# The next batch's first three scores and half a block of values, issued among the last three lifts of the batch before

**Profile.** One profiled execution on the slowest core, in us unless ns is written; L12 is line 12 of the kernel. 1 busy time (PEld: TensorE's weight loads), 2 busy tenths in 40 slices (PEclk: granted clock), 3 DMA queues, 4 the chain that ended last, 5 costly groups with the idle time before them and its releaser, 6 DMA issues.

```text
span 836.6 us, 18749 instructions
## 1 busy us (share of the span) xinstructions
PE 769.3 (92%) x7260; PEld 251.7 (30%) x7260; DVE 736.5 (88%) x1337; ACT 670.4 (80%) x1293; POOL 312.6 (37%) x423
## 2 busy tenths in 40 slices
PE   4299999999999999999999999999999999999991
PEld 3133233322323332332333223332233333233330
DVE  2298998899988999899988999889998899899991
ACT  1289898888978887888878888788897888798881
POOL 3024513433515246154332454253361534522133
PEclk9699999999999999999999999999999999999996
DMA  9896597258982588756983569815888458853100
GB/s 248 200 286 119 201 238 192 72 98 237 231 213 62 148 179 233 186 114 199 176 198 122 114 216 260 206 50 95 236 225 213 96 149 160 230 155 58 16 20 21
DMA packets 195726, 135.39 MB, mean 162 GB/s; under 512 B 177488, under 2 KB 177488, under 8 KB 195632
## 3 DMA queue, kind: packets, MB, share of 16 engines
q1 hardware_dynamic: 192800, 131.65, 63.7%
q10 hardware_dynamic: 2832, 2.49, 1.6%
HBM read 87.79 MB, written 9.36 MB: 116 GB/s over the span
## 4 chain that ended last, share of the span: by engine, by line
PE 69%; DVE 22%; ACT 2%; DMA 2%; issue 2%; ACTq 1%; POOL 1%; POOLq 0%; DVEq 0%
PE z L560 33%; PE numer L592 29%; DVE z L864 18%; PE misc L495 3%; ACT probs L775 2%; PE misc L535 2%; PE misc L501 1%; DMA w_val<-in_L_gnn_kernel 1%; PE misc L488 1%; DVE vs L889 1%; ACTq L228 1%; DVE nwt L891 1%; DMA other_st<-parts_dram 1%; PE z L495 1%; DVE norm L807 0%
## 5 line engine op out<-in xcount | busy, mean ns | idle before, releaser
L864 DVE SCALAR_TENSOR_TENSOR z<-z,maskT 128x512 f32<-128x512 f32 (+1 forms) x1152 | 696.0, 676 | 63.0 <-PE z L560 62.0
L775 ACT ACTIVATE probs<-z 128x512 f32<-128x512 f32 (+1 forms) x1152 | 623.2, 591 | 130.6 <-PE z L560 112.7
L560 PE MATMUL z<-self_st,other_st 64*128 64x512 f16 (+1 forms) x2304 | 413.1, 381 | 36.1 <-DVE z L864 15.0
L592 PE MATMUL numer<-probs,vals 128*32 128x256 f32 (+1 forms) x4608 | 359.6, 388 | 0.6
L560 PEld LDWEIGHTS z<-self_st,other_st 64*128 64x128 f16 x2304 | 113.6, 93 | 357.4 <-ACT probs L775 207.3
L369 POOL TENSOR_SCALAR mask<-edges 128x1500 int16<-128x1500 f32 x96 | 138.6, 1444 | 42.4 <-DMA edges<-in_adj 35.3
L592 PEld LDWEIGHTS numer<-probs,vals 128*32 128x32 f32 x4608 | 93.9, 108 | 159.1 <-ACT probs L775 83.7
L403 POOL TENSOR_TENSOR sums<-sums,rden 128x256 f32<-128x256 f32 x24 | 14.9, 622 | 308.9 <-DVE rden L875 308.9
L422 POOL TENSOR_SCALAR mean<-mean 128x4 f32<-128x4 f32 x24 | 5.5, 228 | 126.7 <-DVE mean L878 126.7
L394 POOL TENSOR_TENSOR part<-proj,part 128x512 f16<-128x512 f32 x21 | 23.8, 1158 | 0.0
L495 PE MATMUL misc<-xT,w_proj 128*128 128x512 f32 (+1 forms) x56 | 23.7, 525 | 0.0
(11 more groups left out here) (64 smaller groups left out, 218.8 us busy)
## 6 DMA issues: line engine op xcount, KB each, us to landing
edges<-in_adj SPq DMA_DIRECT2D x88, 750.0 KB, 6.0
parts_dram<-part SPq DMA_DIRECT2D x14, 384.0 KB, 4.6
self_st<-parts_dram SPq DMA_DIRECT2D x56, 96.0 KB, 3.3
other_st<-parts_dram SPq DMA_DIRECT2D x56, 96.0 KB, 4.0
edges<-in_adj SPq DMA_DIRECT2D x8, 468.8 KB
x_sb<-in_x SPq DMA_DIRECT2D x8, 352.0 KB
out<-cent SPq DMA_DIRECT2D x8, 352.0 KB
maskT<-mask SPq DMA_TRANSPOSE x96, 4.2
```

The source lines that it names most:

```text
L560: return nc.tensor.matmul(z[:, v % BUFS, 0:WIDTH[st]], other_st[par][rows, h // RG, c * P:(c + 1) * P], self_st[par][rows, h // RG, st * W ...
L592: m = nc.tensor.matmul(numer[h * OW:(h + 1) * OW, cols], vals[par][:, c, h, :], probs[:, g % PROBS, h, cols], start=c == 0 and half == 0, ...
L775: nc.scalar.activation(slot, bank, ACT.Exp, scale=LOW).then_inc(expd, 1)
L864: nc.vector.scalar_tensor_tensor(bank, bank, FLOOR, maskT[(par + st) % 2][:, c, 0:WIDTH[st]], ALU.max, ALU.mult).then_inc(masked, 1)
```

**Starting point.**

| what | before |
|---|---|
| median of 3 runs | 839.91 us (839.79 to 840.04) |
| the profiled execution's own time | 838.31 us |
| its span | 836.6 us |
| PE busy | 769.3 us, 92% |
| DVE busy | 736.5 us, 88% |
| ACT busy | 670.4 us, 80% |
| mean granted TensorE clock | 0.973 |
| chain that ended last: PE, DVE, ACT | 69%, 22%, 2% |

**Task.**

```python
feats   = einsum('bnf,hfo->bhno', x, kernel)                 # B, N, F = 8, 1500, 64
f_self  = einsum('bnf,hfd->hbnd', x, attention_kernel)       # H, OUT, ATT = 4, 16, 16
f_other = einsum('bnf,hfd->hbdn', x, attention_kernel_2)
scores  = einsum('hbnd,hbdm->hbnm', f_self, f_other)
masked  = a_h * scores
masked  = where(masked >= 0, masked, 0.2 * masked) / sqrt(16)
masked  = masked + where(a_h == 0, -1e9, 0)
attn    = softmax(masked) * (a_h != 0)
out     = relu(einsum('bhnm,bhmo->bhno', attn, feats) + bias)
result  = layernorm(x + out)
```

**Change tried.** A new semaphore `early` counts scores that are issued ahead of the branch. While the last three lifts of a batch are issued, one score of the next batch (units 0, 1, 2) goes in front of each, and the first half of the values of the batch's last block but one goes in front of the third score. The next batch's first group then leaves these out. In the first batch the three scores stand after the load of its stacked operands and in front of the branch. VectorE, in the small body, waits on `early` for units 0 to 2 and on `scored` for the rest; the wait for the next batch's stacked operands moves in front of the last three lifts. The path for large scores computes all its scores behind the branch as before.

```diff
+EARLY = 3
...
             def large_scores(b, par):
                 sp.wait_ge(stacks_in, at(b, 16 * STACK_DMAS, 16 * STACK_DMAS))
+                sp.wait_ge(early, at(b, EARLY, EARLY))
...
+            def early_score(v, b, par):
+
+                pe.wait_ge(expd, at(b, VB, v + 1))
+                scores(v, par, True).then_inc(early, 1)
...
                 else:
                     pe.sem_inc(big_scored, MAXIMA)
                     pe.sem_inc(big_turned, 1)
+                    pe.sem_inc(scored, EARLY)
...
-                            score(v, b, par, large)
+                            if large or v >= EARLY:
+                                score(v, b, par, large)
...
-                        elif not first:
+                        elif not first and n + i > 0:
                             values(GB + g, b - 1, 1 - par, i)
-                for k in range(LB - LIFT_LAG, LB):
-                    lift(k, b, par, large)
+                if not last:
+                    pe.wait_ge(stacks_in, at(b, 16 * STACK_DMAS, 32 * STACK_DMAS))
+                for k in range(LIFT_LAG):
+                    if not last:
+                        if k == 2:
+                            values(GB - VALUES_LAG, b, par, 0)
+                        early_score(k, b + 1, 1 - par)
+                    lift(LB - LIFT_LAG + k, b, par, large)
...
             def batch(b, par, first=False, last=False):
-                pe.wait_ge(stacks_in, at(b, 16 * STACK_DMAS, 16 * STACK_DMAS))
+                if first:
+                    pe.wait_ge(stacks_in, 16 * STACK_DMAS)
+                    for k in range(EARLY):
+                        early_score(k, 0, 0)
                 pe.wait_ge(safe_ready, at(b, 1, 1))
                 small = pe.value_load(safe[par][0:1, 0:1], min_val=0, max_val=1)
...
-            def relu_mask(v, b, par):
+            def relu_mask(v, b, par, large):
...
-                dve.wait_ge(scored, at(b, VB, v + 1))
+                if v < EARLY and not large:
+                    dve.wait_ge(early, at(b, EARLY, v + 1))
+                else:
+                    dve.wait_ge(scored, at(b, VB, v + 1))
```

More of the change, by code:

```diff
@@ L177, in gat_layer @@
         scored = sem("scored")
+        early = sem("early")
         masked = sem("masked")
@@ L918, in units @@
                 for v in range(VB):
-                    relu_mask(v, b, par)
+                    relu_mask(v, b, par, large)
                     if v - PREP_LAG in PREP_AT[VALS_ROUNDS:] and not last:
```

**Effect.** The kernel now needs 1.7% less time.

The changed kernel takes 825.74 us (median of 4 runs, 823.84 to 827.62) against 839.85 us before: a ratio of 0.9833, 95% interval 0.9810 to 0.9856, so 14.1 us or 1.7% less. The profiled execution took 825.92 us against 838.31 us, and its 12.4 us are taken apart here.

The account below looks back on a forecast made before the run. TensorE and VectorE were taken as nearly full inside batches, the remaining time lying at seven draining boundaries. Boundaries 5.6, clock 1.3 and start 1.2 sum to 8.1 us of 839.9, giving 831.8 us, range 828 to 836.5.

Parts of the forecast that it names:

- VectorE's own branch: At batch boundaries: VectorE has a branch of its own, shown by no row, estimated at TensorE's 0.81 us plus up to 0.2.
- 5.6 us for seven: Seven batch boundaries: VectorE's gap falls from 1.73 to about 0.9 us, 0.8 us each, 5.6 us in all.
- the lead should hold through the batch: Behind each boundary: as TensorE and VectorE are advanced together, the time gained should last through the batch; no separate size.
- TensorE's branch alone: At batch boundaries: what goes is VectorE's wait for TensorE's branch, behind which TensorE stands 0.81 us after the last lift.
- The clock: Where it falls behind boundaries: first masks no longer wait for slow matmuls; about half of 0.9 us back at perhaps three, 1.3 us.
- The way named to end on the other side: TensorE's branch 0.3 us later, longer idling, clock falls at all seven boundaries, 0.9 us each: near 842 us; slower 0.05.
- The start: First batch: with scores ahead of the branch, about 1.2 us go of the 1.38 us of issue after the stacks land.

**Why the prediction was right in direction and too small.**

The prediction was 831.8 us in a range of 828 to 836.5; the kernel took 825.74 us, against 839.85 before. The direction and the place were right: the time lay at the seven boundaries between batches, in VectorE's wait for the first scores of the next batch. That is the main cause of the gain. From the start of the old batch's last mask to that of the new batch's first one VectorE took 2.33 us (in front of the fourth batch, as the times below) and now takes 0.56, its pace inside a stage. A batch at full clock takes 96.86 us in place of 98.07, so 1.2 us remain of it. With the early values alone and the scores behind the branch, the wait stayed (2.34 us) and the kernel took 840.89 us; so the scores are what the gain needs.

**The step that failed: VectorE's own branch.** The prediction put it at "TensorE's 0.81 us plus up to 0.2" and let VectorE's gap fall only "from 1.73 to about 0.9 us: 0.8 us for a boundary, 5.6 us for seven". The gap fell to nothing, and seven boundaries gave about 8.4 us (1.2 each at full clock). The trace before already held the answer, not in the rows of the views but in the records of the two sequencers, here at the first boundary (us from the span's start):

```
                         flag load starts   branch ends   engine's work around it
before  VectorE                    130.93        131.61   old masks until 132.50, first new mask 134.22
        TensorE                    132.66        133.42   last lift 132.56, first new score 133.74
after   VectorE                    129.78        130.46   masks without a pause, first new one 131.26
        TensorE                    131.40        132.14   next score 132.60
```

VectorE loads its flag and branches while its masks still run; TensorE reaches its own load only with the last lift, which waits for the last mask, and so pays in full. It is the same at all seven boundaries: VectorE's load starts 1.57 us ahead of the end of the last old mask, in both kernels, and TensorE's 0.16 us behind that end before the change and 0.05 us behind it after. One engine's price was carried over to another that pays none. How far VectorE's branch is hidden has a limit: with its flag load done twice a gap of 0.11 to 0.13 us opened at six of seven boundaries and one of 0.47 us at the other. A batch at full clock stayed at 96.86 us, and the kernel took 826.76 us, inside the spread of the changed one (823.84 to 827.62). The Trainium skill, in "Perfetto Trace Analysis", section "DVE / Act Engine Instruction (TENSOR_ADD, Activation, etc)", describes that a sequencer pushes an instruction into a wait queue and is then ready to decode the next one. This trace agrees for VectorE: the load stands at 130.93 us, 1.57 us ahead of the end of the masks.

**What bounds the gain from the other side** is a wait that returns. The prediction said that "the lead should hold through the batch" and put nothing against it; that step failed too. Of the 1.77 us that went at the first mask, 0.59 come back at the fifth, whose score stands behind TensorE's branch, half a block of values and three transposes; from there on the lead holds. With TensorE's branch taken out of the changed kernel this wait was gone (0.68 us to the fifth mask in place of 1.27) and the kernel took 822.08 us. Without the early half block of values it was longer: 0.54 us more in front of the fourth mask, a batch of 97.40 us in place of 96.86, 829.58 us in all. The prediction gave the values no price of their own; moving them early is worth nothing alone and 0.54 us a batch once the scores are early.

**What made up the wait:** the prediction named TensorE's branch alone. With its flag load, branch and unused body taken out of the kernel before, VectorE's gap was 0.80 us in place of about 1.7 and a batch 97.17 us against 98.07. So the branch was about half of the wait, and the other half was the order, a first score behind a last lift that waits for the last mask. The early scores remove both in front of the first mask; the 0.59 us at the fifth are what the branch still costs. The whole kernel without the branch took 827.07 us, which the spread does not tell from the changed kernel's 825.74: where large scores can be ruled out, leaving the branch out is nearly as good as the change (its batch at full clock is 0.3 us longer), and with both the kernel took 822.08 us.

**The clock** was mis-sized: 1.3 us were put on it, at perhaps three boundaries. It had fallen behind four, at about 1.3 us each, and fell behind none in the changed kernel; two falls inside batches at 1.2 us took part of that back, a net of 2.7 us in the profiled pair. The way named to end on the other side, a fall at all seven boundaries because the last lift and with it TensorE's branch come 0.3 us later, did not happen: behind the last mask's end the lift did start 0.31 us later at the first boundary, but TensorE's flag load 0.11 us sooner, so the branch was not put off. **The start** was right: 1.2 us put down, 1.24 us measured in the profiled pair. The size is known to about half a microsecond: in one profile of each kernel the first mask starts at 37.1 to 38.1 us in the five with early scores and at 38.7 to 39.5 us in the three without. In sum 5.6 + 1.3 + 1.2 against 8.4 + 2.7 + 1.24, 12.3 us of the 12.4 between the two profiled executions. The medians differ by 14.1 us; what the further 1.7 us are was not settled, since only profiled executions show the clock by stretch. Of the 6.1 us between the forecast and the measured median, 2.8 are thus the boundaries, 1.4 the clock, and most of the rest is this unsettled part.

That fewer pauses keep the clock up is argued, not shown. In one profile each, the two kernels in which VectorE waits about 1.7 us at a boundary (before, and the early values alone) show falls at boundaries, four and three, and the other six kernels none in 42 boundaries; but the clock also held at three boundaries of the kernel before, whose gaps were nearly the same (1.67 to 1.73 us where it held, 1.66 to 1.83 where it fell). The mean granted clock of every timed execution for which it was recorded, start and end included, leans the same way: a median of 0.967 (0.951 to 0.973) in 31 executions of those two kernels and of 0.977 (0.966 to 0.983) in 24 of the other six.

**What to carry to other kernels.**

Where a pipeline drains at a seam, list for each engine when its flag load and branch are issued, from the sequencers' records: here the engine with a backlog passed them without a pause, and the one that waited for the last result paid them in full. As a first try, put as many units of the next part ahead of the seam as the wait is long in units of the pacing engine (here 1.77 us against masks of 0.6 us, three scores; with one score a batch took 97.17 us in place of 96.86, and two or four were not tried). Then look at what stands between the seam and the first unit that was not moved, because the wait returns there. A piece that is worth nothing by itself may be worth half a microsecond beside another, as the values were here, so test the parts alone and together.

**What the runs showed of the hardware that was not expected.**

- VectorE's flag load and branch ran 1.57 us ahead of the end of its masks; TensorE's load began 0.10 us after the start of its last lift. Taking the two steps out of TensorE's program was worth 0.90 us a batch before the change and 0.59 after it; on VectorE the masks ran past them without a pause in the changed kernel.
- On VectorE and TensorE a branch itself is short at the heads of the batches: its records last 43 to 88 ns, the flag load's 0.30 to 0.55 us. TensorE's last one, which jumps over the unused bodies at the end of the program, has a record of 3.77 us before and 3.27 us after, while its last matmuls end. The Trainium skill, in "Advanced Engine Details and Errata", section "Control Flow Timing", gives a compare-and-branch about 108 ns. The records at the heads of the batches here are shorter, 88 ns at most; but from the start of the branch to the start of the engine's next sequencer instruction it is 89 ns on VectorE and 129 ns on TensorE at the first boundary before, so whether the two differ depends on what the page counts.
- The clock's falls did not all go with the pauses at the boundaries. They also turned up 38 to 42 us behind a batch's first mask: in the changed kernel twice, with the early scores alone three times, with two flag loads and with the changed kernel without TensorE's branch twice each, with the early values alone once, and in one profile each of the other three kernels not at all. There TensorE idles for masks between which VectorE does other work (0.73 and 0.25 us in the changed kernel, 2.96 of 4.00 us busy); in other batches of the same kernel TensorE stood the same 0.73 and 0.25 us there and kept the full clock.
